# Row stride of four activation tiles: 628 columns to 640

## The edit

The tiles of xt, at, t and s get rows of TQ = 640 columns (2560 bytes), of which the first 628 are used as before. The distance between the tiles of a pair, and the places of what lies behind them, grow with PAIR by 768 bytes. All other tiles (c_hi and c_lo of the edge counts, q, gate_s, k_exp) keep 628. Five columns of one f32 each, used by the normalization, become slices of one tile of eight, since the misc area would otherwise be too long.

```diff
--- before.py
+++ after.py
@@ -37,7 +37,7 @@
     KF = D // 128
     HW = D // 2
     HK = KF // 2
-    TP = 628
+    TP, TQ = 628, 640
     TH = TP // 2
     LASTH = N - TH
     DH = 64
@@ -179,7 +179,7 @@
         R1 = o_raw + HALF
         R1S = 2 * NT * D * 4
         R2 = R1 + R1S
-        PAIR = 2 * KF * TP * 4
+        PAIR = 2 * KF * TQ * 4
         RC = R2 + PAIR
         CS = (NT * TP * 4 + 31) // 32 * 32
         VS = (NT * TH * 4 + 31) // 32 * 32
@@ -192,8 +192,8 @@
         w_lo = [at(f"w_lo{b}", o_w + (2 * b + 1) * HALF, [128, KF, HW], f32r) for b in range(2)]
         w_raw = [at(f"w_raw{b}", o_raw + b * HALF // 2, [128, HK, HW], f32) for b in range(2)]
 
-        xt_hi = at("xt_hi", R1, [128, KF, TP], f32r)
-        xt_lo = at("xt_lo", R1 + PAIR // 2, [128, KF, TP], f32r)
+        xt_hi = at("xt_hi", R1, [128, KF, TQ], f32r)
+        xt_lo = at("xt_lo", R1 + PAIR // 2, [128, KF, TQ], f32r)
         x1 = at("x1", R1, [T, NT, D], f32)
         part = at("part", R1 + R1S // 2, [T, NT, D], f32)
         gate_s = at("gate_s", R1 + R1S // 2, [128, HK, TP], f32)
@@ -202,7 +202,7 @@
 
         TAIL = R2 + RGS
         k_tok = at("k_tok", R2, [T, NT, D], f32)
-        at_lo = at("at_lo", R2, [128, KF, TP], f32r)
+        at_lo = at("at_lo", R2, [128, KF, TQ], f32r)
         k_exp = at("k_exp", TAIL, [128, 2, TP], f32)
         q_s = at("q_s", TAIL, [T, 2, HW], f32)
         o_s = at("o_s", TAIL, [T, 2, HW], f32)
@@ -211,8 +211,8 @@
         q_t = [at("q_first", R2 + HK * TP * 4, [128, HK, TP], f32),
                at("q_second", TAIL + 2 * TP * 4 + KF * 512, [128, HK, TP], f32)]
         bias_o = at("bias_o", TAIL + 2 * TP * 4 + KF * 512, [T, 2, D], f32)
-        t2_hi = at("t2_hi", R2, [128, KF, TP], f32r)
-        t2_lo = at("t2_lo", R2 + PAIR // 2, [128, KF, TP], f32r)
+        t2_hi = at("t2_hi", R2, [128, KF, TQ], f32r)
+        t2_lo = at("t2_lo", R2 + PAIR // 2, [128, KF, TQ], f32r)
         XE = KF * B * 4
         xe_hi = at("xe_hi", R2, [128, KF, B], f32r)
         xe_lo = at("xe_lo", R2 + XE, [128, KF, B], f32r)
@@ -224,15 +224,15 @@
         c_lo = at("c_lo", RC + RCS // 2, [T, NT, TP], f32r)
 
         v_tok = at("v_tok", RG, [T, NT, D], f32)
-        at_hi = at("at_hi", RG, [128, KF, TP], f32r)
+        at_hi = at("at_hi", RG, [128, KF, TQ], f32r)
         g_hi = at("g_hi", RG, [T, NT, HW], f32r)
         g_lo = at("g_lo", RG + RGS // 2, [T, NT, HW], f32r)
 
         y_g = [at("y_first", R1 + R1S // 2, [T, NT, D], f32), at("y_second", R2, [T, NT, D], f32)]
         assert R1S // 2 <= 4 * XE
 
-        s_hi = at("s_hi", RC, [128, KF, TP], f32r)
-        s_lo = at("s_lo", RC + PAIR // 2, [128, KF, TP], f32r)
+        s_hi = at("s_hi", RC, [128, KF, TQ], f32r)
+        s_lo = at("s_lo", RC + PAIR // 2, [128, KF, TQ], f32r)
         o_route = RC + PAIR
 
         x_s = at("x_s", RC, [T, NT, D], f32)
@@ -266,11 +266,12 @@
         b0_s = following("b0_s", [128, KF], f32, 4)
         st = following("st", [T, 2, 6], f32, 4)
         mv = following("mv", [T, 2], f32, 4)
-        ve = following("ve", [T, 1], f32, 4)
-        sq = following("sq", [T, 1], f32, 4)
-        rs = following("rs", [T, 1], f32, 4)
-        rt = following("rt", [T, 1], f32, 4)
-        nm = following("nm", [T, 1], f32, 4)
+        col = following("col", [T, 8], f32, 4)
+        ve = col[:, 0:1]
+        sq = col[:, 1:2]
+        rs = col[:, 2:3]
+        rt = col[:, 3:4]
+        nm = col[:, 4:5]
         k_m2 = following("k_m2", [128, 2, 2], f32, 4)
         k_nm = following("k_nm", [128, 2], f32, 4)
         k_sum = following("k_sum", [128, KF, 2], f32, 4)
@@ -316,7 +317,7 @@
         moving = lambda key: PS(key)[:, :, 0:TH]
 
         def halved(t, k, p=128):
-            return t[0:p, k, :].rearrange("p (c n) -> p c n", c=2)
+            return t[0:p, k, 0:TP].rearrange("p (c n) -> p c n", c=2)
 
 
         ready = [sem(f"psum_ready{n}") for n in range(RING + SIDE)]
```

## The computation

```python
xn = _layernorm(x)
x = x + gnn(xn, src, dst, W_self0, W_neigh0, b0, W_self1, W_neigh1, b1) + mix(xn, Wq, Wk, Wv, Wo, bo)
x = x + ffn(_layernorm(x), router_w, w1, w2, shared_gate_up, shared_down, shared_gate_w)

def sage_layer(h):                       # two of them, relu between
    mean = segment_sum(h[src], dst) * deg_inv
    return h @ W_self + mean @ W_neigh + b
def mix(x):                              # linear attention, 16 heads of 64
    q, k, v = heads(x @ Wq), heads(x @ Wk), heads(x @ Wv)
    q = softmax(q, axis=-1) * DH ** -0.5; k = softmax(k, axis=-2)
    return merge(q @ (k^T @ v)) @ Wo + bo
def ffn(x):                              # top 2 of 8 experts, and a shared one
    routed = sum of the two chosen experts: silu(x @ w1[e]) @ w2[e], weighted
    gate, up = split(x @ shared_gate_up)
    return routed + sigmoid(x @ shared_gate_w) * ((silu(gate) * up) @ shared_down)
```

## Baseline

| | |
|---|---|
| median of 3 runs | 1251.9 us (1249.73 to 1253.54) |
| profiled execution, its own time | 1250.13 us |
| its span in the trace | 1248.3 us |
| granted TensorE clock, mean | 1.0 of 2.4 GHz |
| PE, matmuls | 1223.8 us busy (98%), 7269 instructions |
| PEld, weight loads | 1068.5 us (86%) |
| DVE (VectorE) | 586.4 us (47%) |
| ACT (ScalarE) | 463.0 us (37%) |
| POOL (GpSimd) | 62.0 us (5%) |
| DMA | 164.09 MB, mean 131 GB/s |

### One profiled run, no edit

The page is one execution under the profiler, slowest core; times in us unless marked ns, Lnnn a source line. Parts: engine busy times, 40 slices in busy tenths (PEclk is TensorE's granted clock), DMA queues, the critical chain, the costliest instruction groups (busy, mean ns, idle before and its releaser), DMA issues.

```text
span 1248.3 us, 17970 instructions
## 1 busy us (share of the span) xinstructions
PE 1223.8 (98%) x7269; PEld 1068.5 (86%) x7269; DVE 586.4 (47%) x832; ACT 463.0 (37%) x581; POOL 62.0 (5%) x77
## 2 busy tenths in 40 slices
PE   6999999999999999999999999999999999999998
PEld 4677778988688898988778899979989989989986
DVE  6876666335633213232235352235455455455455
ACT  6666544322421102121122332225455445445440
POOL 2000000000000000000000033020000000000003
PEclk9999999999999999999999999999999999999999
DMA  5120004302053301153010443273765765765747
GB/s 187 44 76 18 18 18 166 128 7 68 13 197 129 114 1 68 68 166 134 30 38 1 151 136 102 68 270 135 269 208 195 269 215 189 269 221 182 268 160 259
DMA packets 79152, 164.09 MB, mean 131 GB/s; under 512 B 7189, under 2 KB 7455, under 8 KB 79098
## 3 DMA queue, kind: packets, MB, share of 16 engines
q1 hardware_dynamic: 65442, 129.86, 30.2%
q10 hardware_dynamic: 9160, 18.76, 4.0%
q0 software_dynamic: 4496, 14.73, 3.3%
HBM read 139.43 MB, written 23.89 MB: 131 GB/s over the span
## 4 chain that ended last, share of the span: by engine, by line
PE 94%; DVE 3%; ACT 2%; DVEq 1%; issue 0%; ACTq 0%; DMA 0%; SPq 0%
PE ps L1265 28%; PE ps L1267 28%; PE ps L1266 28%; PE ps L1325 6%; PE ps L1307 2%; PE ps L1370 1%; DVE src_oh L922 1%; DVE w_lo L863 1%; ACT w_hi L580 0%; PE ps L1354 0%; PE ps L1402 0%; PE ps L1379 0%; PE ps L1456 0%; ACT dst_oh L592 0%; DMA dst_i<-in_dst 0%
## 5 line engine op out<-in xcount | busy, mean ns | idle before, releaser
L863 DVE TENSOR_TENSOR w_lo<-w_raw,w_hi 128x2048 fp32r<-128x2048 f32 x108 | 243.2, 2289 | 168.7 <-ACT w_hi L580 168.0
L580 ACT CAST w_hi<-w_raw 128x2048 fp32r<-128x2048 f32 x108 | 202.1, 1912 | 131.4 <-PE ps L1267 65.4
L1266 PE MATMUL ps<-xe_lo,w_hi 128*128 128x256 f32 x512 | 144.9, 283 | 0.0
L1267 PE MATMUL ps<-xe_hi,w_lo 128*128 128x256 f32 x512 | 144.9, 283 | 0.0
L1265 PE MATMUL ps<-xe_hi,w_hi 128*128 128x256 f32 x512 | 144.9, 283 | 0.0
L1325 PE MATMUL ps<-dst_oh,src_oh 125*128 125x314 f16 (+1 forms) x800 | 110.6, 299 | 12.7 <-ACTq L594 7.6
L1325 PEld LDWEIGHTS ps<-dst_oh,src_oh 125*128 125x128 f16 (+1 forms) x800 | 83.0, 105 | 39.9 <-DVEq L926 14.6
L1265 PE MATMUL ps<-w_hi,he_hi 128*128 128x512 f32 x256 | 101.0, 394 | 0.0
L1266 PE MATMUL ps<-w_lo,he_hi 128*128 128x512 f32 x256 | 99.7, 389 | 0.0
L1267 PE MATMUL ps<-w_hi,he_lo 128*128 128x512 f32 x256 | 99.7, 389 | 0.0
L1265 PEld LDWEIGHTS ps<-xe_hi,w_hi 128*128 128x128 f32 x512 | 98.3, 192 | 0.3
(11 more groups left out here) (240 smaller groups left out, 2182.3 us busy)
## 6 DMA issues: line engine op xcount, KB each, us to landing
w_raw<-in_L_ffn_w SPq DMA_DIRECT2D x64, 1024.0 KB, 5.5
w_raw<-in_L_gnn_W_neigh SPq DMA_DIRECT2D x8, 1024.0 KB, 5.8
w_raw<-in_L_gnn_W_self SPq DMA_DIRECT2D x8, 1024.0 KB, 5.3
w_raw<-in_L_ffn_shared_gate_up SPq DMA_DIRECT2D x8, 1024.0 KB, 6.7
expert_rows<-y_s ACTq DMA_DIRECT2D x32, 256.0 KB, 5.3
w_raw<-in_L_mix_Wv SPq DMA_DIRECT2D x4, 1024.0 KB, 8.4
w_raw<-in_L_mix_Wk SPq DMA_DIRECT2D x4, 1024.0 KB, 5.0
w_raw<-in_L_mix_Wq SPq DMA_DIRECT2D x4, 1024.0 KB, 5.5
```

The source lines that it names most:

```text
L580: copy(w_hi[b][:, s * HK:(s + 1) * HK, :], w_raw[s][:, :, :]).then_inc(hi_done, 1)
L863: V_.tensor_tensor(w_lo[b][:, k, :], w_raw[s][:, :, :], as32(w_hi[b][:, k, :]), ALU.subtract).then_inc(lo_done, 1)
L1266: mat(out_ap, lh, rl, start=False, stop=False)
L1267: return mat(out_ap, ll, rh, start=False, stop=stop)
```

## On the chip

About level: a run takes 0.49% less time than it did.

The changed kernel takes 1245.3 us (median, 1244.4 to 1246.2) against 1251.9 us before: ratio 0.9951, 95% interval 0.9936 to 0.9966, faster by half a per cent. Its profiled execution took 1245.3 us, with a span of 1243.5 us; that of before took 1250.1 us, near the low end of its range. Lines of kernel.py behind line 270 are one higher than before.

What follows compares the result with a forecast made beforehand. The prediction took TensorE to bound the kernel nearly everywhere. From about 1252 us it took off 1680 passes x 5.4 ns = 9.1 us, with at most a microsecond from the moving side, giving 1243 us, range 1240 to 1254.

Steps and rivals of the forecast that it cites:

- The chain of waits is TensorE's: Nearly the whole kernel: the chain of waits that ended last is 94% PE, so a nanosecond per matmul counts in full.
- The expert loop's passes as the yardstick: Expert stage, 512-column passes: 226.7 ns with he stationary against 232.1 with xt, so 5.4 ns a pass could come back.
- The rival, that he is fast for its place in a loop: Expert stage: the 5.4 ns belongs to he's place or loop, not the stride; time stays at 1252 us; same 0.37.
- The reason for the gain: Rows of xt, at, t, s: with 2560 bytes all eight k rows start at a 512-byte block of their tile, before only k=0.
- The count of passes: V, Q, O, neighbour products, second self product, shared down: 1680 passes at 5.4 ns, 9.1 us, 0.7% of the time.
- At most a microsecond from the moving side: Passes of 314 and 256 columns: 177 and 176 ns above their columns at 2.4 GHz, so at most a microsecond gained.
- The sign against the gain: Rows k=0, already at a block's start, look no faster than the others; this speaks for no gain, 1252 us; same 0.37.

## Afterwards

### Why the prediction was right

The prediction was 1243 us with a range of 1240 to 1254, faster as the likelier side; the kernel took 1245.3 us against 1251.9.

**The main cause.** TensorE's passes of 512 columns of weights past a stationary slice of an activation tile became shorter. With rows of 2560 bytes, every 512-byte slice that is loaded from xt, t and s begins a multiple of 512 bytes from the start of the weights that stream meanwhile ("in position" below); with 2512 most did not. In position such a pass takes 227 ns from start to start, where it took 232.3 before: 1440 passes give 7.2 us. The proof is a pair of runs. With every tile except the weights moved by 32 bytes the kernel took 1254.8 us, and the passes with xt, t, s or he (the experts' hidden tile, in position from the start) stationary were all slow, 232.6 to 233.3 ns. With every tile moved by 32 bytes, weights too, it took 1245.5 us and the same passes 227 ns. Why the two places act on each other no run shows.

**The chain of waits is TensorE's, so nanoseconds a pass count in full.** Right. 94% of the chain was PE before and after, and the sum of the passes (7.6 us) is about what was found: 7.05 us between landmarks of the two traces behind the opening, 6.6 and 7.5 us between medians, 7.1 us between executions with the same mean clock.

**The expert loop's passes as the yardstick.** The prediction took the difference between passes with xt, in rows of 2512 bytes, and passes with he, in rows of 1024 bytes, as what could be gained: 5.4 ns. That was the right comparison: xt came down from 232.3 to 227.5 ns, beside 226.9 for he. The rival, that he is fast for its place in a loop, was wrong: moved by 64 bytes inside the loop he took 233.4 ns and the kernel 1250.8 us, and xt is fast outside any loop.

**The reason for the gain was half right, and luck helped.** The prediction held that all eight rows would start at the start of a block of 512 bytes of their own tile. True, but the block has to be counted from the weights: with xt, t, s and he unchanged against each other, 32 bytes against the weights cost the whole gain. The prediction did not ask where each tile begins. That all tiles of xt, t and s begin in position is a second effect of the same edit: a pair now takes 40,960 bytes, which is 80 x 512, where before the lo tiles of xt and t began 128 bytes off and the tiles of s 256 and 384. The prediction did not weigh this, so that it came out well for three of the four tiles is luck.

**The count of passes was the term that missed.** The prediction counted 1680, four tiles at 5.4 ns, 9.1 us. The 240 passes with at stationary gained nothing (231.5 and 231.4 ns). The start of at_hi moved with the others, from 320 to 64 bytes off, because two tiles of 12,576 bytes each lie ahead of it, and the prediction looked only at the stride; at_lo is in position and its passes were not fast either. That 64 bytes off are slow is shown with he (233.4 ns); that at would take 227 ns with both its parts in position was not run. With 1440 passes and 5.0 ns in the mean the sum is 7.2 us.

**At most a microsecond from the moving side.** Right: passes with xt or t moving went from 145.6 to 145.3 ns, 0.4 us for all. But it does not hold in general, as the passes of the experts' first product show below.

**The sign against the gain, that rows k=0 looked no faster.** It was read rightly and then proved no hindrance, but it is not explained. Its premise held in part only: counted from the weights, the row k=0 was in position before in xt_hi, t_hi and at_lo, but not in xt_lo, t_lo or s. Yet the two passes with xt_hi stationary in that row took 230.5 and 232.6 ns, no 227. Nor was a row in position fast in the kernel with he rows of 1152 bytes (k=4: 231.7 ns), where the eight rows together lost 5.0 ns in the mean. With at_hi 64 bytes off and at_lo in position the three passes of a row took 227.1, 235.2 and 232.0 ns; with at_hi 128 bytes off all took 232 to 235. So a pass's time also depends on its neighbours' slices. Which load delays which pass stays open.

The Trainium skill, in TensorE: Matmul & The Clock Gate, section Back-to-back issue gap, gives N/2.4 + 2.5 ns as the gap of an isolated matmul once the clock is up, which is 215.8 ns for 512 columns, and about 131 ns a matmul for a sustained stream of loads and matmuls at N=512. The f32r passes here are such a stream and stay above both, at 226.7 ns, and the measurement decides. The f16 passes of the edge counts, of 314 columns, take 10.69 us for 80, 133.6 ns each; they agree with the 133.3 of the formula.

The same page, section Step-by-step: what each phase is for, says that loading the next weights takes no SBUF read bandwidth from the running matmul. The runs here measured no bandwidth. But for f32r operands the two runs with the 32 bytes show that the two are not without effect on each other: the same loads beside the same stream cost 5 to 6.4 ns more when the two lie differently to each other, and the measurement decides.

### What to carry to other kernels

Where f32r matmuls of 512 columns follow each other without a gap, choose row length and base together so that every stationary slice begins a multiple of 512 bytes from the start of the moving tile; here it gave 5 ns of 232 a pass. Every slice counts, as single ones in position among others that are not were not fast here (k=4 above, 231.7 ns). Padding rows alone is not enough: check the start of each tile, since a tile of odd size ahead of it moves it off again, as here in front of at. Before trusting such a rule for another shape measure it, by the distance from start to start in a stretch where nothing waits: here the 256-column passes wanted the opposite.

### What the hardware showed that was not expected

- The relative place counts, and a common shift did nothing. All tiles 32 bytes later: 1245.5 us; all but the weights: 1254.8 us. With both parts of a tile 16 bytes off (xt), 32 (t), 48 (s) and 64 (he), a 512-column pass took 233.4, 232.5, 232.6 and 233.4 ns, against 227 in position: any of these distances costs nearly the whole. As each was tried on another tile, the small differences between them say nothing about the distance.
- The passes with 256 columns moving and w stationary are slower in that same position: 120.0 ns in it, 116.7 ns with the moving tile 32 bytes off, over 1536 passes 5.1 us. A kernel with he in position and xe out of it was not tried; from these numbers it might gain an estimated 5 us more.
- The records of the weight loads of 512-column passes show nothing of this: 188 ns for full slices of xt before and after, and for he before and when moved by 64 bytes. The distance between the matmuls' starts does, and the mean length of their records (for the third pass of a row 389 to 390 in position against 395 to 397 ns out of it). For the 256-column passes the record of the load does change, from 192 to 188 ns. The groups with every tile moved by 32 bytes, then with every tile but the weights:

```profile
L1266 PEld LDWEIGHTS ps<-xe_hi,w_hi 128*128 128x128 f32 x512 | 98.4, 192 | 0.3
```

```profile
L1266 PEld LDWEIGHTS ps<-xe_hi,w_hi 128*128 128x128 f32 x512 | 96.2, 188 | 0.4
```

- The granted clock of one and the same kernel differs between executions: the kernel before took 1249.4 to 1250.7 us where its mean was 1.000, and 1252.6 to 1254.3 us where it was 0.997. That is 3 us and more, near half of the effect studied here, so executions are best compared at the same mean clock.
